# Six dependent softmax steps: spread between large VectorE operations, or taken in one run

**Trace summary.** The page is one execution under the profiler, slowest core; times in us unless marked ns, Lnnn a source line. Parts: engine busy times, 40 slices in busy tenths (PEclk is TensorE's granted clock), DMA queues, the critical chain, the costliest instruction groups (busy, mean ns, idle before and its releaser), DMA issues.

```text
span 301.0 us, 8104 instructions
## 1 busy us (share of the span) xinstructions
PE 274.9 (91%) x2934; PEld 187.8 (62%) x2934; DVE 255.3 (85%) x437; ACT 109.7 (36%) x267; POOL 28.7 (10%) x38
## 2 busy tenths in 40 slices
PE   6897999999999999999999999999999999999896
PEld 5654676566657666665676656566765666576553
DVE  2699988889988888898888889988888898888661
ACT  4433243443432244334323443442344344323112
POOL 2001001111110011111101111110011111101110
PEclk9599999999999999999999999999999999999999
DMA  7999999999999999999999999999999999750000
GB/s 262 436 425 427 422 427 421 425 427 424 425 432 422 425 432 422 424 407 393 366 376 364 386 376 398 391 354 384 366 367 369 400 396 381 289 216 2 3 0 2
DMA packets 10505, 105.83 MB, mean 352 GB/s; under 512 B 1152, under 2 KB 1664, under 8 KB 2432
## 3 DMA queue, kind: packets, MB, share of 16 engines
q1 hardware_dynamic: 10352, 105.39, 86.3%
q10 hardware_dynamic: 144, 0.31, 0.4%
HBM read 105.70 MB, written 0.00 MB: 351 GB/s over the span
## 4 chain that ended last, share of the span: by engine, by line
PE 67%; issue 13%; DVE 8%; POOL 5%; ACT 3%; DMA 1%; DVEq 1%; ACTq 0%; POOLq 0%
PE u_ps L567 16%; PE z_ps L537 12%; PE z_ps L541 11%; PE z_ps L545 8%; PE z_ps L542 8%; PE s_ps L557 7%; POOL weights_by_row L262 5%; DVE hidden L402 3%; ACT weights L303 2%; DVE xl L392 2%; DMA first_sb<-in_first 1%; PE z_ps L567 1%; DVE exp_bias L430 1%; ACT weights L301 1%; PE u_ps L664 1%
## 5 line engine op out<-in xcount | busy, mean ns | idle before, releaser
L402 DVE TENSOR_TENSOR hidden<-z_ps,neg_bias 128x800 f32<-128x800 f32 x128 | 123.4, 984 | 28.4 <-PE z_ps L545 28.4
L293 ACT CAST xh<-xt 128x800 fp32r<-128x800 f32 x96 | 79.3, 856 | 60.4 <-PE z_ps L545 50.5
L392 DVE TENSOR_TENSOR xl<-xt,xh 128x800 fp32r<-128x800 f32 x96 | 92.4, 963 | 2.0 <-ACT xh L293 1.9
L541 PE MATMUL z_ps<-xh,w_hi 128*128 128x512 f32 x192 | 75.6, 394 | 0.4 <-DVE hidden L402 0.4
L567 PEld LDWEIGHTS u_ps<-x,weights_by_row 128*32 128x32 f32 x1500 | 43.5, 109 | 38.7 <-issue 38.7
L567 PE MATMUL u_ps<-x,weights_by_row 128*32 128x128 f32 x1500 | 50.7, 274 | 17.9 <-POOL weights_by_row L262 11.2
L542 PE MATMUL z_ps<-xh,w_lo 128*128 128x512 f32 x192 | 64.0, 348 | 0.0
L262 POOL TENSOR_TENSOR weights_by_row<-weights,first_sb 128x400 f32<-128x400 f32 x31 | 26.9, 868 | 259.1 <-ACT weights L303 259.1
L545 PE MATMUL z_ps<-xl,w_hi 128*128 128x512 f32 x192 | 51.3, 349 | 0.0
L557 PE MATMUL s_ps<-hidden,f_col 128*1 128x384 f32 (+1 forms) x512 | 49.6, 505 | 1.1 <-DVE hidden L402 1.1
L537 PE MATMUL z_ps<-xt,first_sb 128*128 128x288 f32 (+1 forms) x128 | 48.3, 500 | 0.0
(11 more groups left out here) (69 smaller groups left out, 89.0 us busy)
## 6 DMA issues: line engine op xcount, KB each, us to landing
x<-in_behavior SPq DMA_DIRECT2D x32, 1600.0 KB, 7.7
xt<-in_behavior_t SPq DMA_DIRECT2D x31, 1600.0 KB, 9.3
xt<-in_behavior_t SPq DMA_DIRECT2D x4, 400.0 KB, 5.0
first_sb<-in_first ACTq DMA_DIRECT2D x1, 307.5 KB, 4.3
later_sb<-in_later SPq DMA_DIRECT2D x1, 258.5 KB, 19.2
cand<-in_candidate SPq DMA_DIRECT2D x1, 192.0 KB, 4.8
cand<-in_candidate SPq DMA_DIRECT2D x1, 64.0 KB, 4.2
out_logit<-logit SPq DMA_DIRECT2D x1, 1.8 KB
```

Source lines behind the costliest of these rows:

```text
L293: nc.scalar.copy(xh[g][:, :], xt[q][:, g, :]).then_inc(xh_made, 1)
L392: nc.vector.tensor_tensor(xl[g][:, :], xt[q][:, g, :], xh[g][:, :].bitcast(F32), ALU.subtract).then_inc(xl_made, 1)
L402: nc.vector.tensor_tensor(hidden[q % 2][:, g, :, :].rearrange("p t (b s) -> p t b s", s=PARTS), z, nb.to_broadcast([P, TILES, EACH, PARTS] ...
L541: nc.tensor.matmul(z[:, a:b], w_hi[:, :], xh[g][:, a:b], start=True, stop=False)
```

**Timings so far.**

| | before |
|---|---|
| time, median of 3 (us) | 304.12 (303.32 to 304.25) |
| time of the profiled execution (us) | 302.84 |
| its span (us) | 301.0 |
| TensorE busy, matmul | 274.9 us, 91% |
| VectorE busy | 255.3 us, 85% |
| ScalarE busy | 109.7 us, 36% |
| GpSimd busy | 28.7 us, 10% |
| HBM read | 105.70 MB, 351 GB/s over the span |
| mean granted TensorE clock | 0.989 |

**Task.**

```python
W_b, W_c = (fc1_w[:E], fc1_w[E:])
h = jax.nn.relu(jnp.einsum('bse,eh->bsh', behavior_emb, W_b) + (candidate_emb @ W_c)[:, None, :] + fc1_b)
scores = jnp.einsum('bsh,h->bs', h, fc2_w[:, 0]) + fc2_b[0]
attn = jax.nn.softmax(scores, axis=-1)
user_interest = jnp.einsum('bse,bs->be', behavior_emb, attn)
x = jnp.concatenate([user_interest, candidate_emb], axis=1)
z = jax.nn.relu(x @ mlp1_w + mlp1_b)
logit = (z @ mlp2_w + mlp2_b)[:, 0]
```

**Change tried.** VectorE takes all six softmax steps of chunk c-1 between low half 0 and low half 1 of chunk c+1; before, they were spread over the rest of the period, the last one behind low half 2. ScalarE takes the exponents of chunk c-1 ahead of high half 2 instead of behind it. The number and the size of the operations stay the same.

```diff
--- before.py
+++ after.py
@@ -345,9 +345,9 @@
                     bias_times_f2()
                 if flush:
                     copy_pooled4(c - 2, u_ps)
-                next_half(2)
                 if phase >= 1:
                     exponents(c - 1, (q + 1) % 2, phase <= 2)
+                next_half(2)
                 if flush:
                     copy_pooled_t(c - 2, u_ps)
 
@@ -465,30 +465,23 @@
             def period(c, q, phase):
                 nq = (q + 1) % X_BUFS
 
-                def step(n):
-                    if phase >= 1:
-                        softmax(c - 1, (q + 1) % 2, n, phase <= 2)
-
                 biased_max(c, q, 0, phase < 2)
                 biased_max(c, q, 1, phase < 2)
                 if phase == 0:
                     negative_bias(1)
                 if phase != LAST:
                     low_half(c + 1, nq, 0)
-                step(0)
+                if phase >= 1:
+                    for n in range(SOFTMAX_STEPS):
+                        softmax(c - 1, (q + 1) % 2, n, phase <= 2)
                 if phase != LAST:
                     low_half(c + 1, nq, 1)
-                step(1)
                 biased_max(c, q, 2, phase < 2)
-                step(2)
                 if phase == 0:
                     shifts()
-                step(3)
                 biased_max(c, q, 3, phase < 2)
-                step(4)
                 if phase != LAST:
                     low_half(c + 1, nq, 2)
-                step(5)
                 if phase == LAST:
                     inverses(0, 0)
```

**Outcome.** The kernel now needs 3.2% less time.

The changed kernel takes 293.92 us (median of 4 runs, 293.8 to 294.06) against 303.72 us for the kernel before beside it (303.12 to 304.25). The ratio is 0.968, 95% interval 0.966 to 0.970: 9.8 us less.

A forecast was written before the change was run, and what follows sets the result against it. TensorE, waiting for the mask, bounded the kernel before; VectorE would bound the changed one at 8.2 to 8.32 us a chunk. Saving 0.4 to 0.5 us in some 30 chunks, 12 to 15 us, gave 290.5 us, range 287 to 296.

The forecast's parts named there:

- this wait goes: TensorE's wait for the mask before the weighted sum, about 0.60 us a chunk and 17.9 us in all, should disappear.
- VectorE became the limit: VectorE, with slack before, should become the limit just above TensorE and lose its idle time, at 8.2 to 8.32 us.
- what VectorE occupies in a period: On VectorE per chunk: four maxima 3.60, three low halves 2.76 and the six-step run 1.96 us, together 8.32 us.
- The lower bound of 8.2 us: VectorE's period if low halves behind a step are a little shorter than the at most 0.92 us assumed.
- the period before: Steady-state time of one chunk in the kernel before, 8.72 us between first maxima on VectorE, filled by TensorE.
- What TensorE alone would need: TensorE's steady period without its wait for the mask: 8.72 - 0.60 = 8.12 us.
- TensorE should not be held by the later maxima: Later third and fourth maxima should not delay TensorE; the fourth ends about a microsecond before the next score needs it.
- The predicted way to a loss: TensorE waits for banks or scores, VectorE still for the third product; near 318 us; chance of slower 0.05.
- the 0.5 us of the run: Extra VectorE time of six dependent steps run together, 1.96 us in the tail, over the same steps spread out.

**Why the prediction was right, and where a size was off.**

The measured 293.9 us lie in the predicted range of 287 to 296 us, 3.4 us above the point of 290.5.

- The main cause of the gain: TensorE waited 17.9 us in 30 weighted sums for the mask, because the last softmax step stood behind low half 2 on VectorE. The prediction said that this wait goes, and it did. Moving that one step ahead of the low half, and nothing else, took the time from 303.74 to 285.57 us. VectorE's part of the change without ScalarE's gave 294.47 us, nearly the 293.92 us of both.
- The main cause of the gain's size: VectorE became the limit, as predicted. In the steady periods it has no wait, and its operations add up to the period of 8.35 us from start to start. One small dependent operation more cost 7.8 us in the changed kernel (301.71 us) and nothing in the kernel before (303.89 against 303.75 us). Of the 18.2 us that the one moved step gives, the changed kernel, with its run of six, gives back 8.3 us.
- A size that was off: what VectorE occupies in a period, put at 8.2 to 8.32 us. It is 8.35. The low halves were put too high (2.76 us against 2.70), the run too low (1.96 us against 2.05), since the tail from which it was read has fixed addresses. In the loop the sixth step reads a column named by a register, and comes 0.09 us later; with a fixed column the period was 8.26 us and the time 291.92 us. The lower bound of 8.2 us assumed low halves shorter than 0.90 us, and in the changed kernel each occupies 0.90 us. The point of 290.5 us is 13.6 us below the 304.1 us of then, which over 30 periods is a period of about 8.27 us; the 0.08 us between that and 8.35 make about 2.4 us.
- A second size: the period before, put at 8.72 us from one chunk. Successive chunks differ (8.72 us, then 8.60 us for the next, 278.78 - 270.18), and the mean over 14 is 8.67. That is 0.05 us times 30, another 1.5 us. The kernel before itself measured 0.4 us less this time (303.72 us), and so the parts come to about the 3.4 us. What TensorE alone would need came out of the same chunk, at 8.12 us; with the one moved step the period was 8.02 and 8.06 us.
- A step that missed, without a price of its own: TensorE should not be held by the later maxima, argued from the fourth and the next scores. The bank that is waited for is that of the third maximum, needed by product 1 of the next chunk, and the weight load waits there 28 times, 13.7 us in all, about 0.5 us a period. It is how TensorE meets an engine that is slower by 0.3 us a period. The wait shrank to 10.3 us when a fixed column shortened VectorE's run, and grew to 19.3 us when a seventh step lengthened it.
- The predicted way to a loss was that VectorE waits as before and the 0.5 us of the run come on top. It did not come: VectorE's idle time ahead of its maxima fell from 28.4 to 2.7 us.
- The loads from HBM did not set the period: the kernel with the one moved step loads the same bytes, its DMA moved 426 GB/s against 414 in the changed kernel (from 58 to 234 us), and it was 8.3 us faster. At 426 GB/s the 3.28 MB of a chunk take about 7.7 us, an estimate from these rows, less than any period here.

The busy shares alone would have misled. After the change TensorE's matmuls are busy 95% of the span and VectorE 91%, and VectorE is the limit. Part of the 91% is the start and the tail: from 58 to 234 us VectorE is busy 170.3 of 176 us, 97%, and the matmuls 172.7 us, 98%. The last 3% of VectorE are the gaps in its run of dependent steps, which count as not busy, so starts from one operation to the next say more than the share. The Trainium skill, in "Perfetto Trace Analysis", section "Identifying the Most-Contended Engine", calls matmul busy time a bad measure of how close TensorE is to its limit, and occupancy a fair one for VectorE. As far as a ranking goes, this trace agrees: ranked by matmul busy time TensorE would come first, and VectorE's 97% is near its limit.

**What to carry to other kernels.**

When an engine waits for a long chain of small operations, find the one of them that stands behind something large, and move that one; here gathering the whole chain paid for every dependence between its members, 293.9 us against 285.6. Before dependent operations are put side by side on an engine, add up what each of its operations occupies from start to start over a whole period, and compare that with what the present limit would need without its wait: here 8.35 against about 8.05 us. Take the period as a mean over many turns, and read the cost of a run from inside the loop, not from unrolled code at its end.

**What the runs showed of the hardware.**

- Two neighbouring VectorE operations that don't depend on each other overlap by about 0.08 us (a maximum of 0.98 us has the next one 0.90 us behind it); where the second waits for the first, there are 0.03 to 0.04 us between them instead. The 128x416 transpose occupied 0.53 us in front of a low half, in the kernel before, and 0.64 us in front of the reduction that reads it, in the changed kernel. The Trainium skill, in "VectorE: DVE Perf Modes", section "The DRAIN you can't avoid", reports the same time for eight copies with a semaphore after each as with one after the last, and concludes that the semaphore costs nothing extra. In both kernels here the transpose signals a semaphore when it is done; what differs is whether the next operation waits for it, and that came to 0.11 us. For such waits the measurement decides.
- The sixth step, a small operation of 0.22 us, started 0.34 us after the start of the one it depends on when its address came from a register, and 0.25 us after it with a fixed address. In the kernel before, the same operation with its register stood behind a large low half of 0.95 us, and began 0.87 us after that half's start, overlapping it by the usual 0.08 us, which leaves no sign of the cost.
